# Splitting the next head's weights in small pieces over two steps of an attention kernel

**Trace summary.** The page is one execution under the profiler, slowest core; times in us unless marked ns, Lnnn a source line. Parts: engine busy times, 40 slices in busy tenths (PEclk is TensorE's granted clock), DMA queues, the critical chain, the costliest instruction groups (busy, mean ns, idle before and its releaser), DMA issues.

```text
span 1553.6 us, 24108 instructions
## 1 busy us (share of the span) xinstructions
PE 1437.5 (93%) x8130; PEld 1220.3 (79%) x8130; DVE 1192.2 (77%) x2776; ACT 946.4 (61%) x2289; POOL 620.3 (40%) x596
## 2 busy tenths in 40 slices
PE   4799999999999999999999999999899898899997
PEld 4688778788888787888788887887787665788875
DVE  7787877877778787877777778788999857777742
ACT  5677677766777677766776777676666533232210
POOL 5445443534454445443544355345433113223200
PEclk9899999999999999999999999999999999999998
DMA  4310211111021112111201021111000442011000
GB/s 145 124 28 28 69 55 28 57 40 55 28 68 34 53 35 68 32 55 28 69 28 55 28 69 30 54 32 52 28 28 27 148 186 82 28 55 58 24 15 14
DMA packets 25499, 83.08 MB, mean 53 GB/s; under 512 B 7184, under 2 KB 8080, under 8 KB 21152
## 3 DMA queue, kind: packets, MB, share of 16 engines
q0 software_dynamic: 13600, 42.48, 8.7%
q1 hardware_dynamic: 11152, 38.90, 7.2%
q10 hardware_dynamic: 624, 0.15, 0.0%
HBM read 79.41 MB, written 2.10 MB: 52 GB/s over the span
## 4 chain that ended last, share of the span: by engine, by line
PE 71%; DVE 17%; issue 5%; ACT 5%; POOL 1%; DMA 0%; DVEq 0%; SPq 0%; ACTq 0%; POOLq 0%
PE M L1512 16%; PE O L1566 14%; PE S L1531 11%; PE M L1767 9%; PE S L1512 7%; PE T L1553 6%; DVE prob L1035 3%; DVE pT L1025 3%; PE T L1853 1%; PE T L1512 1%; PE S L1519 1%; PE T L1842 1%; POOL kv_raw L544 1%; ACT wq L860 1%; PE T L1572 1%
## 5 line engine op out<-in xcount | busy, mean ns | idle before, releaser
L1035 DVE CUSTOM_DVE_ANT_0 prob<-S,mask,rms 128x640 f32<-128x640 f32 x256 | 225.8, 882 | 146.8 <-PE S L1531 145.1
L544 POOL DMA_INDIRECT kv_raw<-in_kv,rows x256 | 277.3, 1083 | 125.5 <-issue 62.5
L1531 PE MATMUL S<-kT,qT 128*128 128x320 f32 x1536 | 284.4, 322 | 26.3 <-DVE kT L1364 25.2
L1531 PEld LDWEIGHTS S<-kT,qT 128*128 128x128 f32 x1536 | 243.8, 194 | 60.8 <-issue 48.4
L674 ACT ACTIVATE pT<-T 128x512 fp32r<-128x512 f32 x320 | 188.6, 590 | 158.6 <-PE T L1553 157.9
L1566 PE MATMUL O<-pT,vc 128*128 128x512 f32 x768 | 242.7, 424 | 20.2 <-DVE pT L1025 19.9
L591 POOL TENSOR_TENSOR vc<-kv_raw,vc 128x512 fp32r<-128x512 f32 x64 | 84.0, 1312 | 430.0 <-ACT vc L826 430.0
L1025 DVE TENSOR_TENSOR pT<-T,pT 128x512 fp32r<-128x512 f32 x320 | 220.7, 690 | 41.4 <-ACT pT L674 39.4
L1767 PE MATMUL M<-wq,xT 128*128 128x512 f32 x768 | 213.3, 426 | 17.6 <-DVE wq L965 12.5
L679 ACT ACTIVATE prob<-prob,nbias 128x640 f32<-128x640 f32 x256 | 211.7, 827 | 25.3 <-DVE nbias L1035 19.5
L1553 PE MATMUL T<-ident,prob 128*128 128x128 f32 x1280 | 197.0, 278 | 2.1 <-DVE prob L1049 2.1
(11 more groups left out here) (289 smaller groups left out, 2308.7 us busy)
## 6 DMA issues: line engine op xcount, KB each, us to landing
wq_raw<-in_wq SPq DMA_DIRECT2D x8, 1024.0 KB, 4.8
wo_raw<-in_wo SPq DMA_DIRECT2D x8, 1024.0 KB, 4.9
wkv_raw<-in_wkv SPq DMA_DIRECT2D x8, 512.0 KB, 3.3
kv_raw<-in_kv,rows POOLq DMA_INDIRECT x256, 3.1
w_raw<-in_w SPq DMA_DIRECT2D x2, 1024.0 KB, 7.2
res<-in_x SPq DMA_DIRECT2D x8, 256.0 KB, 3.1
we_raw<-in_we SPq DMA_DIRECT2D x2, 1024.0 KB, 7.4
out_x<-osb SPq DMA_DIRECT2D x8, 256.0 KB, 3.2
```

Source lines behind the costliest of these rows:

```text
L544: pool.indirect_dma_start(kv_raw[:, n.par, t, :], None, io["kv"], bass.IndirectOffsetOnAxis(ap=rows[:, n.c, t:t + 1], axis=0))\
L1035: dve.tensor_tensor_reduce(prob[:, n.par, h, :].rearrange("p (a k) -> p a k", a=2), S[:, h % 2, :, 0:HALF], mask[:, n.c, :].rearrange("p ( ...
L1531: ins = pe.matmul(S[:, h % 2, half, 0:HALF], qT[:, a, h * P:(h + 1) * P], kT[:, b, half * HALF:(half + 1) * HALF], start=(a == 0 and b == ...
```

**Timings so far.**

| what | value |
|---|---|
| time, median of 3 | 1558.3 us |
| the profiled execution: time, span | 1555.35 us, 1553.6 us |
| PE / DVE / ACT / POOL busy, share of the span | 93% / 77% / 61% / 40% |
| chain of waits, share of the span | PE 71%, DVE 17%, issue 5%, ACT 5%, POOL 1% |
| PE busy in 350-400, 400-450, 450-500 us; granted clock | 46.71, 49.64, 47.20 us of 50; 0.97, 1.00, 0.97 |
| PE in 366-372 us, 306-312 us | busy 2.93 and 4.10 us of 6, granted clock 0.90 and 0.78 |
| DVE L1049 in an ordinary step (at 323.61 us) | 0.55 us |
| ACT idle in an ordinary step before L830, L674, L888 | 0.60, 0.98, 1.42 us |
| POOL L551 (wq, a piece), L618 (wkv), L623 (wo), L565 (w1) | 1.29, 2.37, 4.59, 4.57 us each |
| ACT L860 (wq), L884 (wo), a copy of 512 columns (L888) | 1.90, 1.91, 0.60 us each |

**Task.**

```python
q = jnp.einsum('bsd,ed->bse', x, Wq).reshape(bsz, seqlen, HQ, D)   # HQ 32, D 128
k = jnp.einsum('bsd,ed->bse', x, Wk).reshape(bsz, seqlen, HK, D)   # HK 8
v = jnp.einsum('bsd,ed->bse', x, Wv).reshape(bsz, seqlen, HK, D)
...                                                # rmsnorm, rope, cache from pages
scores = jnp.einsum('bqhd,bkhd->bhqk', q, k_all) * SCALE
probs = jax.nn.softmax(jnp.where(valid, scores, -1e+30), axis=-1)
o = jnp.einsum('bhqk,bkhd->bqhd', probs, v_all)
return jnp.einsum('bse,de->bsd', o.reshape(bsz, seqlen, HQ * D), Wo)
...
w = weight[adapter_ids]                            # _L1_cond_ref
return jnp.einsum('bsi,boi->bso', x, w)
```

**Patch.** For the next head, `wq`, `wkv` and `wo` are now copied on ScalarE in pieces of 512 columns (`wkv` in two of 2x256), each counted by its semaphore. GpSimd waits for each copied piece and subtracts it in two halves of 256 columns. `wq` is still split in step 6, with its four copies spread over that step; `wkv` is half split in step 6 and half in step 7, `wo` half in step 1 and half in step 2, there ahead of the gathers. TensorE waits chunk by chunk. The gathered expert weight `w1` is subtracted in four pieces in place of one. The opening splits `wq` by chunk as well. SyncE's loop over the heads is written out.

```diff
@@ -464,18 +466,16 @@
             sp.dma_start(ids2[:, :], io["ids2"]).then_inc(f.ids_in, 16)
             for dst, name in ((sel2, "sel2"), (slots, "slots"), (lb2, "lb2"), (keys1, "keys1")):
                 sp.dma_start(dst[:, :], io[name]).then_inc(f.small_in, 16)
-            with sp.Fori(0, NG - 1) as g:
-
-                sp.wait_ge(z.wq_lo, g + 1)
-                sp.wait_ge(z.wq_hi, g + 1)
-                sp.dma_start(wq_raw[:, :, :], io["wq"][bass.ds(g + 1, 1)].rearrange("a p k e -> p (a k) e")).then_inc(z.w_in0, 16)
-                sp.wait_ge(z.wkv_lo, g + 1)
-                sp.dma_start(wkv_raw[:, :, :], io["wkv"][bass.ds(g + 1, 1)].rearrange("a p k e -> p (a k) e")).then_inc(z.w_in1, 16)
-                sp.wait_ge(z.wo_lo, g + 1)
-                sp.dma_start(wo_raw[:, :, :], io["wo"][bass.ds(g + 1, 1)].rearrange("a p k e -> p (a k) e")).then_inc(z.w_in2, 16)
-
-            sp.wait_ge(z.wq_lo, NG)
-            sp.wait_ge(z.wq_hi, NG)
+            for g in range(1, NG):
+
+                sp.wait_ge(z.wq_lo, KC * g)
+                sp.dma_start(wq_raw[:, :, :], io["wq"][g]).then_inc(z.w_in0, 16)
+                sp.wait_ge(z.wkv_lo, 2 * g)
+                sp.dma_start(wkv_raw[:, :, :], io["wkv"][g]).then_inc(z.w_in1, 16)
+                sp.wait_ge(z.wo_lo, REP * g)
+                sp.dma_start(wo_raw[:, :, :], io["wo"][g]).then_inc(z.w_in2, 16)
+
+            sp.wait_ge(z.wq_lo, KC * NG)
             sp.dma_start(raw[:, :, :], io["w0"]).then_inc(f.w0_in, 16)
 
             sp.wait_ge(z.kv_proj, STEPS)
@@ -545,25 +545,45 @@
                                             bass.IndirectOffsetOnAxis(ap=rows[:, n.c, t:t + 1], axis=0))\
                         .then_inc(z.kv_in1 if n.par else z.kv_in0, 16)
 
-            def split_wq():
-
-                for k in range(KC):
-                    pool.tensor_tensor(wq[:, 1, k, :], wq_raw[:, k, :], wq[:, 0, k, :].bitcast(F32),
-                                       ALU.subtract).then_inc(z.wq_lo if k == KC - 1 else z.wq_part, 1)
+            def wq_low(n, k):
+
+                wait(pool, z.wq_hi, KC * n.head(1) + k + 1)
+                half = REP * P // 2
+                pool.tensor_tensor(wq[:, 1, k, 0:half], wq_raw[:, k, 0:half], wq[:, 0, k, 0:half].bitcast(F32), ALU.subtract)\
+                    .then_inc(z.wq_half, 1)
+                pool.tensor_tensor(wq[:, 1, k, half:], wq_raw[:, k, half:], wq[:, 0, k, half:].bitcast(F32), ALU.subtract)\
+                    .then_inc(z.wq_lo, 1)
+
+            def wkv_low(head, i):
+
+                wait(pool, z.wkv_hi, 2 * head + i + 1)
+                for k in (2 * i, 2 * i + 1):
+                    ins = pool.tensor_tensor(wkv[:, 1, k, :], wkv_raw[:, k, :], wkv[:, 0, k, :].bitcast(F32), ALU.subtract)
+                    ins.then_inc(z.wkv_lo if k % 2 else z.wkv_half, 1)
+
+            def wo_low(head, k):
+
+                wait(pool, z.wo_hi, REP * head + k + 1)
+                half = HID // 2
+                pool.tensor_tensor(wo[:, 1, k, 0:half], wo_raw[:, k, 0:half], wo[:, 0, k, 0:half].bitcast(F32), ALU.subtract)\
+                    .then_inc(z.wo_half, 1)
+                pool.tensor_tensor(wo[:, 1, k, half:], wo_raw[:, k, half:], wo[:, 0, k, half:].bitcast(F32), ALU.subtract)\
+                    .then_inc(z.wo_lo, 1)
 
             def gather_w1(b):
                 if b == 0:
                     pool.wait_ge(f.w0_read, 1)
                     pool.wait_ge(f.idx_ready, 1)
                 else:
-                    pool.wait_ge(f.w1_lo, b)
+                    pool.wait_ge(f.w1_lo, KC * b)
                 pool.indirect_dma_start(raw[:, :, :].rearrange("p k n -> p (k n)"), None, io["w1"],
                                         bass.IndirectOffsetOnAxis(ap=rows1[:, b:b + 1], axis=0)).then_inc(f.w1_in, 16)
 
             def split_w1(b):
                 pool.wait_ge(f.w1_hi, b + 1)
-                pool.tensor_tensor(w1[:, 1, :, :], raw[:, :, :], w1[:, 0, :, :].bitcast(F32), ALU.subtract)\
-                    .then_inc(f.w1_lo, 1)
+                for k in range(KC):
+                    pool.tensor_tensor(w1[:, 1, k, :], raw[:, k, :], w1[:, 0, k, :].bitcast(F32), ALU.subtract)\
+                        .then_inc(f.w1_lo, 1)
 
             def gather_lora():
 
@@ -590,6 +610,11 @@
                     wait(pool, z.v_hi, n.count(1, 1))
                     pool.tensor_tensor(vc[:, n.par, 1, :, :], kv_raw[:, n.par, :, P:2 * P],
                                        vc[:, n.par, 0, :, :].bitcast(F32), ALU.subtract).then_inc(z.v_lo, 1)
+                if n.c == 2 and cur:
+                    wo_low(n.k // NB, 2)
+                    wo_low(n.k // NB, 3)
+                if n.c == NB - 1 and nxt and cur:
+                    wkv_low(n.k // NB + 1, 1)
                 if nxt and cur and not (n.it is None and n.k + 2 >= STEPS):
 
 
@@ -612,16 +637,13 @@
                     pool.tensor_tensor(rms[:, d, :], msq[:, d, :], neg_half[:, :], ALU.pow).then_inc(z.rms_ready, 1)
                 if n.before_new_head():
 
-                    wait(pool, z.wq_hi, n.head(2))
-                    split_wq()
-                    wait(pool, z.wkv_hi, n.head(2))
-                    pool.tensor_tensor(wkv[:, 1, :, :], wkv_raw[:, :, :], wkv[:, 0, :, :].bitcast(F32),
-                                       ALU.subtract).then_inc(z.wkv_lo, 1)
+                    for k in range(KC):
+                        wq_low(n, k)
+                    wkv_low(n.head(1), 0)
                 if n.c == 1 and cur:
 
-                    wait(pool, z.wo_hi, n.head(1))
-                    pool.tensor_tensor(wo[:, 1, :, :], wo_raw[:, :, :], wo[:, 0, :, :].bitcast(F32),
-                                       ALU.subtract).then_inc(z.wo_lo, 1)
+                    wo_low(n.k // NB, 0)
+                    wo_low(n.k // NB, 1)
 
 
             pool.wait_ge(z.idx_ready, 1)
...
@@ -672,6 +695,26 @@
                 wait(act, z.p_t, n.count(NT, i + 1))
                 wait(act, z.pv_tile, n.count(NT, i - 1 if i else 0))
                 act.activation(pT[:, tile_buffer(n, i), 0, :], T[:, i % 2, :], ACT.Copy).then_inc(z.pt_hi, 1)
+
+            def wq_high(n, k):
+
+                if n.before_new_head():
+                    if k == 0:
+                        wait(act, z.w_in0, n.heads(16, 32))
+                    act.activation(wq[:, 0, k, :], wq_raw[:, k, :], ACT.Copy).then_inc(z.wq_hi, 1)
+
+            def wkv_high(head, i):
+
+                if i == 0:
+                    wait(act, z.w_in1, 16 * head + 16)
+                act.activation(wkv[:, 0, 2 * i:2 * i + 2, :], wkv_raw[:, 2 * i:2 * i + 2, :], ACT.Copy).then_inc(z.wkv_hi, 1)
+
+            def wo_high(head, k):
+
+                if k == 0:
+                    wait(act, z.w_in2, 16 * head + 16)
+                    wait(act, z.wo_done, head * NB)
+                act.activation(wo[:, 0, k, :], wo_raw[:, k, :], ACT.Copy).then_inc(z.wo_hi, 1)
 
             def exp(n, h):
 
@@ -824,10 +867,17 @@
                     act.activation(kT[:, 0, CACHED:KEYS], T[:, 1, 0:P], ACT.Copy).then_inc(z.kn_hi, 1)
                     wait(act, z.kv_in1 if n.par else z.kv_in0, n.gathered())
                     act.activation(vc[:, n.par, 0, :, :], kv_raw[:, n.par, :, P:2 * P], ACT.Copy).then_inc(z.v_hi, 1)
+                if n.c == 2 and cur:
+                    wo_high(n.k // NB, 2)
+                if n.c == NB - 1 and cur and nxt:
+                    wkv_high(n.k // NB + 1, 1)
                 if nxt:
                     wait(act, z.q_proj, n.count(1, 2))
                     wait(act, z.q_mult, n.count(1, 1))
                     act.activation(qs[:, :], M[:, :], ACT.Copy).then_inc(z.q_copy, 1)
+                if n.c == 2 and cur:
+                    wo_high(n.k // NB, 3)
+                wq_high(n, 0)
                 if prev:
                     pt_hi(n0, 0)
                 if cur:
@@ -855,9 +905,7 @@
                     if prev:
                         wait(act, z.pv_tile, n0.count(NT, 1))
                     act.activation(vn[:, d, 0, :], ks[:, P:2 * P], ACT.Copy).then_inc(z.kv_act, 1)
-                if n.before_new_head():
-                    wait(act, z.w_in0, n.heads(16, 32))
-                    act.activation(wq[:, 0, :, :], wq_raw[:, :, :], ACT.Copy).then_inc(z.wq_hi, 1)
+                wq_high(n, 1)
                 if cur:
                     norm(n, 1)
                 if prev:
@@ -865,10 +913,7 @@
                 if cur:
                     exp(n, 2)
                     norm(n, 2)
-                if n.before_new_head():
-                    wait(act, z.w_in1, n.heads(16, 32))
-                    wait(act, z.kv_proj, n.count(1, 2))
-                    act.activation(wkv[:, 0, :, :], wkv_raw[:, :, :], ACT.Copy).then_inc(z.wkv_hi, 1)
+                wq_high(n, 2)
                 if n.k == STEPS:
                     w0_copy(0)
                     w0_copy(1)
@@ -878,10 +923,12 @@
                     wr_hi()
                     wa_hi()
```

(40 more changed lines are left out.)

**Forecast.** The prediction took TensorE to set the time through the attention steps, losing 7.1 us around each head's change. Saving 5.5 us per head over seven to eight heads gave 41 us, say 38 us: 1520 us, range 1507 to 1543.

**Outcome.** Faster: a run takes 3.6% less time than it did.

The changed kernel takes 1502.89 us (median of 4 runs, 1502.3 to 1504.56) beside 1558.17 us (1556.12 to 1561.51) of the kernel before in the same measurement: ratio 0.9644, 95% interval 0.9628 to 0.966, 55.3 us less. The profiled execution took 1504.56 us, with a span of 1502.8 us, 50.8 us less than the one of before.

A forecast was written before the change was run, and what follows sets the result against it.

The forecast's parts named there:

- main mechanism: Around a head's change, VectorE's SBUF operations last until the GpSimd subtraction they meet ends, so TensorE's next operand is late.
- The forecast sum: Attention heads: 5.5 us saved per head over seven to eight heads, 41 us, say 38 us.
- The loss before the change: Around a head's change: 7.1 us per head, 6.4 us of TensorE waits and 0.7 us of clock dips.
- what remains in the step with `wq`: Of the wq share, about 4.2 us per head, some 3 us goes; three or four operations still meet pieces.
- the late gathers: Step 2: low halves push gathers and norm factors back 2.6 us, costing VectorE a wait and TensorE perhaps 0.4 us.
- the price of the half clock: After TensorE's stops around a head's change, the granted clock dips, estimated at another 0.7 us per head.
- The copies of ScalarE fall into its idle time: Next head's weights: ScalarE copies of 0.6 us each fall into idle time it already has.
- The way to the slower side: Steps 2 and 7: late norm factors stop VectorE 3 us, 15 times; half the stalls remain; 1578 us; slower 0.06.
- The experts' subtraction in four pieces: Experts: frees VectorE for about 1 us each time, but TensorE isn't waiting for it there, so nothing gained.

**Why the direction was right and the size was not.**

**The main cause.** The kernel became 55.3 us faster because TensorE no longer stops twice in each head: a head lost 8.35 us against ordinary steps before and 0.37 us after the change. At each change of the attention head GpSimd subtracted weights in long instructions, and operations of VectorE with all operands in SBUF lasted until the GpSimd instruction beside them had ended. A norm (VectorE's scaling of the probabilities) of 0.55 us took 3.50 us beside one subtraction of 2048 columns (4.59 us), 1.45 us beside pieces of 512 columns, and 0.8 us beside pieces of 256 columns. With that one subtraction cut into four, and nothing else changed, the old kernel fell from 1559.8 to 1530.2 us, although GpSimd worked longer (5.27 us). With all of GpSimd's pieces small, but ScalarE's copies whole and nothing spread over two steps, the time was 1518.9 us, 39 of the 55 us. The other half of the change alone brings much too: with ScalarE's copies and the work spread as after the change, but GpSimd's pieces longer (512 columns for `wq` and `wkv`, 1024 for `wo`), the time was 1508.0 us, 50 of the 55 us. There the norm of the step with `wq` took 0.56 us in place of 1.33 us, since it fell into a gap in which GpSimd waited for ScalarE's next copied piece, and that of the step with `wo` 0.72 us in place of 3.50 us, since it met the end of a piece.

The Trainium skill's page "SBUF — State Buffer", section "SBUF: two separate sides", states that VectorE, in a two-port mode or with two SBUF inputs, and GpSimd share a port pair as an exclusive lock, held for the whole instruction by whichever starts first. The trace agrees: VectorE's 3.50 us ended at 368.20 us, 0.35 us behind the end of GpSimd's 4.59 us at 367.85 us; beside the four pieces of `wo` VectorE's 1.45 us ended at 505.72 us, while GpSimd's pieces ran on to 508.10 us.

**Direction and main mechanism: right; the size was not.** I forecast 38 us less, by this mechanism and at these two places. 1502.9 us lies under the range of 1507 to 1543 us. The forecast sum was 5.5 us per head; it was 8.0 us (150.43 to 142.45 us, median of five heads). The loss before the change was 1.2 us larger than I had it, what remains in the step with `wq` 0.8 us smaller, and the late gathers 0.4 us cheaper. The term that failed most is the price of the half clock (2.7 us per head, not 0.7 us), and one cause, ScalarE's whole copy, was overlooked.

**The loss per head: 8.35 us, not 7.1 us.** I took 6.4 us of stops and 0.7 us for the clock that dips behind them. The stops were less: 6.4 us came from a stretch that ran into the last head, whose stops differ; five steady heads (230 to 1020 us) show 28.1 us of stops, 5.6 us each. The rest, 2.7 us, I put down to the half clock: the step with `wo` lost 4.26 us with a stop of 3.07 us, those of `wq` and after it 4.10 us with a stop of 2.54 us, which leaves 1.2 and 1.6 us. In a kernel with `wo` alone in four pieces, where TensorE stopped for 2.55 us in the step with `wq` in the third and in the fourth head, the step took 20.60 us where the granted clock stayed at 1.00 (2.4 GHz) and 22.20 us where it fell (mean 0.92, with a part at 1.2 GHz): 1.6 us for one dip. From the second head on a head had two of them before the change, with a mean granted clock of 0.83 in the 10 us behind each stop. The dips went with the stops: after the change no stretch of 10 us from 100 to 1070 us has a granted clock below 1.00. The Trainium skill's page "TensorE: Matmul & The Clock Gate", section "HAM oscillation — how this bites in real kernels", describes waits between bursts of matmuls that put TensorE back to half clock each time. The trace of before agrees for its steady heads, but not everywhere: behind the stop of 2.54 us in the first head (at 157.6 us) the granted clock stayed at 1.00, and that step took 20.56 us in place of some 22 us.

**What remains in the step with `wq`: 0.4 us, not 1.2 us.** I put the whole share of this step, 4.2 us, down to GpSimd's pieces and let 1.2 us of it stay, since three or four operations would still meet pieces. In truth ScalarE's whole copy of `wq` (1.90 us) was a cause of its own: it made a turned tile reach VectorE 1.3 us late. With small GpSimd pieces and this copy left whole, the step took 19.59 us and TensorE stopped for 1.58 us; after the change it takes 18.20 us. With only this copy cut (and that of `wkv` moved behind the fifth turned tile), the old kernel took 1541.2 us, 18.6 us less; the step fell from 21.9 to 18.6 us and its stop to 0.56 us, of which about 1.3 us is the tile in time and 0.8 us a norm that now fell into a gap between GpSimd's pieces. The next step, though, rose by 1.4 us, where the whole `wkv` subtraction of 2.40 us stretched a norm to 1.83 us. The change removed both causes, and what stretching is left (0.74, 0.78 and 0.79 us where 0.21, 0.21 and 0.56 us are usual, 1.3 us in all) is less than what VectorE was ahead of TensorE by, but for 0.17 us.

**The copies of ScalarE fall into its idle time: right.** The step that holds the last two copies of `wo` on ScalarE and their subtraction on GpSimd is as long as an ordinary one, 17.76 us.

**Late gathers and norm factors at step 2: right as a wait, too dear in the sum.** VectorE did wait for the norm factors, 0.73 us as a rule; TensorE lost nothing by it, where I had 0.4 us. In the fourth head alone the wait was 2.45 us and TensorE lost 0.93 us, because one gather began late there (1.85 us behind the one before it). The kernel before has such a gap in the same head, 2.16 us, and TensorE lost nothing by it.

**The way to the slower side** (3 us of VectorE's waiting in 15 steps) did not come: its waits for the norm factors sum to 5.4 us in five heads.

**The experts' subtraction in four pieces is worth nothing: right.** With it whole again the changed kernel takes 1502.5 us.

**The last head, not forecast.** VectorE may reuse the buffer of `wo` only when GpSimd has read it to the end; VectorE waited 3.58 us for that and TensorE stopped for 4.80 us. The step that splits `wo` in this head and the one behind it took 43.2 us after the change and 42.2 us before it, so the gain was missing in one of eight heads. The spread over two steps is only a part of this: with `wo` split in one step in pieces of 256 columns VectorE still waited 2.00 us, TensorE stopped for 4.30 us, and the two steps took 42.5 us; with `wo` alone in four pieces of 512 in the old kernel it was 1.04, 3.34 and 42.1 us. Before the change one of VectorE's own operations lasted 4.77 us there beside the whole subtraction, TensorE stopped for 3.67 us, and VectorE had nothing left to wait for.

**What to carry to other kernels.**

When VectorE is the next link before TensorE, look in the timeline for VectorE operations in SBUF that take longer than their like elsewhere, and for the GpSimd instruction that ends just before they do; cutting that one helps even if GpSimd gets slower by it. Price a stop of TensorE with the clock behind it: compare whole steps, not waits. If an operation waits on two engines, take the lateness of each apart before you say how much one fix leaves, and check who else waits for the end of work that you cut or spread out.

**What was not expected of the hardware.**

- A dip of the clock behind the same stop comes and goes. With TensorE's stop at 2.55 us the step was 22 us in some heads (clock 0.92) and 20.6 us in others (clock 1.00); behind stops of 1.18 to 1.58 us the matmuls ran at full pace (1.12 us for six of 320 columns, 0.96 us for three of 512).
- GpSimd's subtraction has a small price per piece: 4.59 us for 2048 columns at once, 2.40 us for 1024, 5.27 us for four of 512 back to back beside VectorE, and 0.70 us from start to start for 256.
- In the fourth head one gather of GpSimd began 1.85 us after the one before it, where 0.30 us is usual, and held the norm factors back. The kernel before has the same gap in this head (2.16 us), and so has every other kernel here (1.79 to 2.16 us), and all of them one of 2.15 us in the seventh head, so it does not come from the change. Its cause stays open.
